# Running the tensor engine's window loop as a hardware loop instead of writing its instructions out

## The chip, the cores and the metric

The kernel runs on one core of a Trainium2 chip. The metric is the device time of one execution in microseconds. Three runs gave 2946.9, 2947.43 and 2947.66 us.

## What is computed

The input `x` is 2 x 2048 x 256 in float32. It is normalised (layer norm without gain) to `xn`. Two branches start from `xn`: a global attention with 16 heads of 16 dimensions, and a two-layer local transformer with windows of 128 tokens. They are multiplied.

```python
xn = _layernorm(x)
s = proj(softmax(q k^T * scale + spatial_bias) v) + layernorm(xn) * gamma + beta
h = xn
for l in range(2):                        # DEPTH
    q, k, v = split(shift_token(h) @ wqkv[l])            # 8 heads of 64
    q, k = rotary(l2norm(q) * q_scale), rotary(l2norm(k) * k_scale)
    h = h + local_attention(q, k, v) @ wo[l]             # this window and the one before
    t = layernorm(shift_token(h)) * ln_g + ln_b
    a, g = split(t @ w1[l] + b1[l]);  h = h + (a * gelu(g)) @ w2[l] + b2[l]
out = x + s * silu(h)
```

## The kernel before

Everything is written by hand with semaphores: each engine has one stream of instructions, `wait_ge` makes the next instruction of an engine wait, `then_inc` counts a semaphore up. A wait can ride on the instruction that follows it. Where two waits stand in a row, the first one needs a semaphore instruction of its own.

**First part**, to about 80 us: eight chunks of 512 tokens are normalised, turned and projected. The function `chunks` gives each engine this loop as a hardware loop (`Fori`) over pairs of chunks, three passes of it and then two chunks written out.

**Second part**, to about 1490 us: the global attention of 16 heads, written out on TensorE.

**Third part**, from about 1492 us: the local transformer. It goes over `NWIN` = 16 windows. In each window there are `ITEMS` = 4 items, that is 2 layers by B = 2 batches. The tensors of a window and of what it carries over stay in SBUF. For each item TensorE does this, in this order, with the work of the item after it (`k + 1`) put between:

1. `transpose_probs` (L1646), two halves. Each waits for `exp_done` of its half, from ScalarE (L981, L984).
2. `project(k + 1)` (L1579 and L1564), `spread_sums` (L1656), `weighted_values` (L1669), `project_o` (L1564).
3. `transpose_qk(k + 1)` (L1598). It waits for `k_turned` from GpSimd (L742) and for the two halves of `q_turned` from VectorE (L1232, L1239 before it).
4. `transpose_h` (L1598 on tile x1T). It waits for `x1_ready` from VectorE (L1300).
5. `project_v(k + 1)`, then the first half of `scores(k + 1)` (L1631).
6. `transpose_normed` (L1700). It waits for `hn_ready` from VectorE (L1316). Then the second half of the scores.
7. `hidden` (L1564, tile hnT), 88 matmuls, and `project_hidden` (L1564, tile pT), 48 matmuls. The latter waits for `gelu_done` and for `u_ready` of VectorE (L1327) at the tiles in `U_WAITS`, the last time before tile 4 of 6.
8. In the second layer alone: `project_heads` and `transpose_y` (L1744).

`spread_sums` waits for `widened` from GpSimd (L755) and then for `pT_kept` from ScalarE, two waits in a row.

ScalarE, VectorE, GpSimd and SyncE run the third part as a hardware loop: `items` gives item 0, then a `Fori` over `NWIN - 1` = 15 passes with four items in its body (`k` = 1, 2, 3 and 4, the last being the next window's first item), then three items. TensorE alone takes the same list from `written_out`, in which `i` is a Python number: all 15 passes stand in its stream, and each wait is against a constant. In a hardware loop a value like `at(i, k)` is a register, and the engine's stream holds an instruction to compute it wherever it is a new one.

```python
def at(i, k, n=1, per=1):
    return i * (ITEMS * per) + (k * per + n)
```

Of the kernel before, what the change touches and what calls it, by code (L numbers as in the profile page):

```python
# [53 lines left out]
NWIN = N // WINDOW  # L54
# [17 lines left out]
ITEMS = LAYERS * B  # L72
# [15 lines left out]
def build(nc, x, wqkT, wvT, wpT, b_proj, gamma, beta, centers, centersT, wqkv, qk_gain, qk_gain_swapped, rotary,  # L88
# [9 lines left out]
    with ExitStack() as top:  # L98
        def sem(name):
            return top.enter_context(nc.semaphore(name))  # L100
# [179 lines left out]
        q_turned = sem("q_turned")  # L280
        k_turned = sem("k_turned")
        qkT_done = sem("qkT_done")
        qT_kept = sem("qT_kept")
        kT_kept = sem("kT_kept")
        v_kept = sem("v_kept")
# [2 lines left out]
        stats_seen = sem("stats_seen")  # L288
        peaks_done = sem("peaks_done")
        exp_done = sem("exp_done")  # L290
        rows_added = sem("rows_added")
        inv_rows = sem("inv_rows")
        pT_done = sem("pT_done")
# [10 lines left out]
        var_done = sem("var_done")  # L304
        rstd_done = sem("rstd_done")
        hn_ready = sem("hn_ready")
        hnT_done = sem("hnT_done")
        hnT_kept = sem("hnT_kept")
        w1_done = sem("w1_done")
# [24 lines left out]
        def at(i, k, n=1, per=1):  # L334

            return i * (ITEMS * per) + (k * per + n)

        def parts_of(k):
            return (k // B) % LAYERS, k % B

        def lanes(b):
            return 4 * b
# [8 lines left out]
        def places(n):  # L351

            first = 0 if n == 0 else LH // 2
            return range(first, first + LH // 2)
# [4 lines left out]
        def final_of(i, k):  # L359

            return i * B + k % B

        def items(engine):

            yield 0, 0, True
            with engine.Fori(0, NWIN - 1) as i:
                for k in range(1, ITEMS + 1):
                    yield i, k, True
            for k in range(1, ITEMS):
                yield NWIN - 1, k, k < ITEMS - 1  # L370

        def written_out():

            yield 0, 0, True
            for i in range(NWIN - 1):
                for k in range(1, ITEMS + 1):
                    yield i, k, True
            for k in range(1, ITEMS):
                yield NWIN - 1, k, k < ITEMS - 1

        def chunks(engine):

            with engine.Fori(0, NCHUNK // 2 - 1) as it:
                for u in range(2):
                    yield it * 2 + u, it, u, True, True
            for u in range(2):
                yield NCHUNK - 2 + u, NCHUNK // 2 - 1, u, u == 0, False
# [1026 lines left out]
        def _(pe):  # L1414
# [153 lines left out]
            def project(i, k, n):  # L1568

                l, b = parts_of(k)  # L1570
                if n == 1:
                    if l == 0:
                        pe.wait_ge(x_window[b], i * 16 + (16 * (k // ITEMS) + 16))
                    pe.wait_ge(x2_ready, at(i, k))
                for f in range(2):
                    out, tokens = banks[:, lanes(b) + n, :], xT[:, l, b, f, 1 - f:1 - f + WINDOW]
                    weights = wqkv_sb[:, l, f, n * INNER:(n + 1) * INNER]
                    if n == 1:
                        last = nc.tensor.matmul(out, tokens, weights, start=(f == 0), stop=(f == 1))  # L1579
                    else:  # L1580
                        last = in_halves(out, tokens, weights, start=(f == 0), stop=(f == 1))
                last.then_inc(qk_ready, 1)
# [11 lines left out]
            def turn_rows(b, at_col, tile):  # L1594

                for r in range(2):
                    rows = slice(r * LD, (r + 1) * LD)
                    last = nc.tensor.transpose(banks[:, lanes(b) + 1 + r, at_col:at_col + LD],  # L1598
                                               tile[rows], ident[rows, rows])
                return last  # L1600

            def transpose_qk(i, k):

                l, b = parts_of(k)
                if l == 0:
                    pe.wait_ge(y_kept, final_of(i, k) + (B * (k // ITEMS) + 1))
                pe.wait_ge(k_turned, at(i, k))
                for j in range(NPAIR):
                    turn_rows(b, j * LD, turned[:, b, 1, j * P:(j + 1) * P])
                for j in range(NPAIR):  # L1610
                    if j % 2 == 0:
                        pe.wait_ge(q_turned, at(i, k, j // 2 + 1, 2))
                    last = turn_rows(b, D + j * LD, turned[:, b, 0, j * P:(j + 1) * P])
                last.then_inc(qkT_done, 1)

            def scores(i, k, n):
                l, b = parts_of(k)
                if k == 0 and n == 0:
                    pe.wait_ge(k_zeroed, 1)
                if n == 0:  # L1620
                    pe.wait_ge(kT_kept, at(i, k))
                    pe.wait_ge(qT_kept, at(i, k))
                    pe.wait_ge(squares_done, at(i, k, 2, 2))
                else:
                    pe.wait_ge(v_kept, at(i, k))
                for j in range(NPAIR // 2):
                    for r in range(PAIR):
                        p = places(n)[j + r * (NPAIR // 2)]
                        rows = slice(r * LD, (r + 1) * LD)
                        col = (p % 2) * 2 * WINDOW  # L1630
                        last = nc.tensor.matmul(banks[:, lanes(b) + p // 2, col:col + 2 * WINDOW],  # L1631
                                                qT[rows, b, head_at(p) // 2, :], kT[rows, l, b, head_at(p) // 2, :],
                                                start=True, stop=True)
                last.then_inc(scores_done, 1)

            def transpose_probs(i, k, n):

                b = k % B
                first = places(n)[0]
                pe.wait_ge(exp_done, at(i, k, n + 1, 2))  # L1640
                for p in places(n):
                    for c in range(2):
                        col = ((p - first) * 2 + c) * LD
                        for r in range(2):
                            rows = slice(r * LD, (r + 1) * LD)
                            last = nc.tensor.transpose(banks[:, lanes(b) + first // 2 + r, col:col + LD],  # L1646
                                                       masked[rows, b, p, c * P:(c + 1) * P], ident[rows, rows])
                last.then_inc(pT_done, 1)
# [37 lines left out]
            def transpose_h(i, k):  # L1686

                l, b = parts_of(k)
                pe.wait_ge(x1_ready, at(i, k))
                for f in range(2):  # L1690
                    last = turn_rows(b, f * LD, x1T[:, l, b, f, 1 - f:1 - f + WINDOW])
                last.then_inc(h_done, 1)

            def transpose_normed(i, k):
                b = k % B
                pe.wait_ge(hn_ready, at(i, k))
                for f in range(2):
                    for r in range(2):
                        rows = slice(r * LD, (r + 1) * LD)
                        last = nc.tensor.transpose(banks[:, lanes(b) + 1 + 2 * r, D + f * LD:D + (f + 1) * LD],  # L1700
                                                   hn[rows, b, f * P:(f + 1) * P], ident[rows, rows])
                last.then_inc(hnT_done, 1)
# [48 lines left out]
            project_v(0, 0)  # L1751
            for n in range(2):
                scores(0, 0, n)
            for i, k, more in written_out():
                for n in range(2):
                    transpose_probs(i, k, n)
                if more:
                    project(i, k + 1, 1)
                spread_sums(i, k)
                weighted_values(i, k)  # L1760
                if more:
                    project(i, k + 1, 0)
                project_o(i, k)
                if more:
                    transpose_qk(i, k + 1)
                transpose_h(i, k)
                if more:
                    project_v(i, k + 1)
                    scores(i, k + 1, 0)
                transpose_normed(i, k)  # L1770
                if more:
                    scores(i, k + 1, 1)
                hidden(i, k, range(FULL, FULL + 4))
                hidden(i, k, range(2))
                hidden(i, k, range(FULL + 4, SHARED + 1))
                hidden(i, k, range(2, FULL))
                project_hidden(i, k)
                if is_final(k):
                    project_heads(i, k)
                    transpose_y(i, k)  # L1780
# [81 lines left out]
```

## Time and profile before

| | |
|---|---|
| median of three runs | 2947.43 us |
| the profiled execution | 2946.9 us |
| its span, first to last instruction | 2945.1 us |
| mean granted TensorE clock | 0.993 |
| TensorE matmuls busy | 2904.8 us, 99% |
| VectorE busy | 2326.0 us, 79% |
| ScalarE busy | 2270.9 us, 77% |
| GpSimd busy | 1109.4 us, 38% |
| instruction fetches of queue q8 | 350, 5.73 MB |

PE is TensorE's matmul side and PEld its weight loads, which overlap. DVE is VectorE, ACT is ScalarE, POOL is GpSimd. The ends of matmuls are modelled, so a busy PE can hide a short wait. Semaphore, register and branch instructions are not counted as busy on any engine. The clock is the share of TensorE's full speed that was granted.

### The profile page before, as it was taken

How to read it: one execution, taken by the hardware profiler on the slowest of the kernel's cores; microseconds unless marked ns; L12 is line 12 of the kernel's file. 1: busy time of each engine (PE TensorE's matmuls, PEld its weight loads, DVE VectorE, ACT ScalarE, POOL GpSimd, SP SyncE). 2: the span in 40 equal slices, each digit the busy share in tenths (PEclk: the TensorE clock that was granted, in tenths of full speed). 3: DMA queues.
4: the chain of work that ended last, by engine and by line, in shares of the span. 5: the costliest groups of instructions: out<-in, count | busy, mean ns of one | idle time of the engine just before them, and what ended most of it. 6: DMA issues, size and time to landing. Idle time of an engine off the chain costs nothing.

```text
span 2945.1 us, 109762 instructions
## 1 busy us (share of the span) xinstructions
PE 2904.8 (99%) x44672; PEld 1911.8 (65%) x44672; DVE 2326.0 (79%) x4219; ACT 2270.9 (77%) x4379; POOL 1109.4 (38%) x1835
## 2 busy tenths in 40 slices
PE   8999999999999999999989999999999999999998
PEld 4455555555555555555557777777777777777776
DVE  8888988888888888888857677677777667767675
ACT  4599999999999999999966666666666666666664
POOL 5411121122122211211145555555555554655554
PEclk9899999999999999999999999999999999999999
DMA  7631111111111111111121111111111111111110
GB/s 232 213 112 39 49 49 42 45 49 49 38 49 49 45 38 49 49 43 44 44 66 41 32 37 32 46 45 36 33 38 36 46 45 34 32 36 41 46 43 5
DMA packets 157345, 154.42 MB, mean 52 GB/s; under 512 B 17794, under 2 KB 130946, under 8 KB 156930
## 3 DMA queue, kind: packets, MB, share of 16 engines
q1 hardware_dynamic: 156930, 148.15, 16.0%
q8 instruction: 350, 5.73, 0.8%
q14 instruction: 65, 0.53, 0.1%
HBM read 89.37 MB, written 58.72 MB: 50 GB/s over the span
## 4 chain that ended last, share of the span: by engine, by line
PE 95%; DVE 3%; issue 1%; ACT 1%; SPq 0%; DMA 0%; POOL 0%; DVEq 0%; POOLq 0%; ACTq 0%
PE banks L1564 29%; PE banks L1500 15%; PE banks L1462 15%; PE banks L1517 15%; PE banks L1631 4%; PE banks L1579 4%; PE banks L1669 4%; PE banks L1598 3%; PE banks L1646 3%; PE banks L1656 1%; PE banks L1487 1%; DVE xn L1101 1%; DVE pair_max L1157 0%; DVE xn L1091 0%; DVE rest L1108 0%
## 5 line engine op out<-in xcount | busy, mean ns | idle before, releaser
L1157 DVE TENSOR_REDUCE pair_max<-banks 128x1 f32<-128x1024 f32 x1024 | 1219.8, 1222 | 146.2 <-PE banks L1462 116.2
L925 ACT ACTIVATE probs<-banks 128x512 f32<-128x512 f32 x2048 | 1158.4, 598 | 65.1 <-PE banks L1500 5.3
L1500 PE MATMUL banks<-q_aug,k_aug 98*32 98x512 bf16 x8192 | 1145.6, 381 | 0.8 <-ACT probs L925 0.4
L1462 PE MATMUL banks<-k_aug,q_aug 96*32 96x512 bf16 x8192 | 820.8, 383 | 5.2 <-ACT v_all L892 3.3
L1517 PE MATMUL banks<-probs,v_cur 128*32 128x256 f32 x8192 | 797.2, 378 | 0.2
L1500 PEld LDWEIGHTS banks<-q_aug,k_aug 98*32 98x32 bf16 x8192 | 392.9, 95 | 198.1 <-ACT probs L925 5.7
L1517 PEld LDWEIGHTS banks<-probs,v_cur 128*32 128x32 f32 x8192 | 367.1, 110 | 166.6 <-ACT acc_sb L906 0.8
L654 POOL TENSOR_SCALAR row_max<-pair_max 128x1 f32<-128x1 f32 x508 | 131.2, 280 | 888.3 <-DVE pair_max L1157 888.3
L1462 PEld LDWEIGHTS banks<-k_aug,q_aug 96*32 96x32 bf16 x8192 | 310.9, 97 | 218.3 <-DVE pair_max L1157 10.8
L1564 PE MATMUL banks<-hnT,w_sb 128*64 128x128 f32 (+1 forms) x5632 | 323.9, 275 | 0.9 <-ACT hnT L1008 0.9
L1564 PEld LDWEIGHTS banks<-hnT,w_sb 128*64 128x64 f32 (+1 forms) x5632 | 308.5, 137 | 25.0 <-ACT hnT L1008 25.0
L949 ACT ACTIVATE masked<-banks 128x512 f32<-128x512 f32 x128 | 76.5, 598 | 298.6 <-DVE masked L1222 263.9
L728 POOL TENSOR_TENSOR norms<-norms,half_power 128x4 f32<-128x4 f32 (+1 forms) x192 | 232.4, 1220 | 178.7 <-DVE norms L1254 178.7
L1267 DVE CUSTOM_DVE_ANT_0 masked<-banks,mask,norms 128x256 f32<-128x256 f32 x512 | 212.4, 482 | 56.4 <-PE banks L1631 56.4
L1564 PE MATMUL banks<-wqkv_sb,xT 128*64 128x512 f32 x1024 | 246.5, 602 | 0.0
L1245 DVE TENSOR_REDUCE norms<-masked 128x8 f32<-128x512 f32 x128 | 87.2, 681 | 167.5 <-ACT masked L949 167.5
L1564 PE MATMUL banks<-pT,w_sb 128*64 128x128 f32 x3072 | 179.6, 273 | 0.0
L1564 PEld LDWEIGHTS banks<-pT,w_sb 128*64 128x64 f32 x3072 | 169.2, 137 | 1.7
L993 ACT COPY pT<-banks 128x1024 f32<-128x1024 f32 x128 | 123.3, 1015 | 55.5 <-PE banks L1646 55.5
L1327 DVE SCALAR_TENSOR_TENSOR pT<-banks,b_sb,pT 128x128 f32<-128x128 f32 (+1 forms) x384 | 113.1, 344 | 56.5 <-PE banks L1564 56.4
L755 POOL TENSOR_TENSOR oT<-row_sums,one 128x512 f32<-128x512 f32 x64 | 66.5, 1038 | 204.9 <-DVE row_sums L1285 204.9
L1564 PEld LDWEIGHTS banks<-oT,wo_sb 128*64 128x64 f32 x2048 | 115.9, 137 | 37.3 <-DVE oT L1292 19.8
(144 smaller groups left out, 4033.5 us busy)
## 6 DMA issues: line engine op xcount, KB each, us to landing
acc_scratch<-acc_sb SPq DMA_DIRECT2D x128, 256.0 KB, 2.4
heads_win<-acc_scratch SPq DMA_DIRECT2D x512, 64.0 KB
q_aug<-q_parts SPq DMA_DIRECT2D x192, 64.0 KB, 2.2
k_aug<-k_parts SPq DMA_DIRECT2D x192, 64.0 KB, 2.2
q_parts<-parts SPq DMA_DIRECT2D x16, 384.0 KB, 3.1
k_parts<-parts SPq DMA_DIRECT2D x16, 384.0 KB, 4.0
x_in<-in_x SPq DMA_DIRECT2D x10, 512.0 KB, 4.9
xT_scratch<-xnT SPq DMA_DIRECT2D x8, 512.0 KB, 5.3
```

The costliest lines, as they stand in the source:

```text
L654: last = nc.gpsimd.tensor_scalar(row_max[:, q:q + 1], pair_max[:, group % 2, q, 0:1], pair_max[:, group % 2, q, 1:2], None, ALU.max)
L728: nc.gpsimd.tensor_tensor(norm, norm, half_power[:, 0:last - first], ALU.pow).then_inc(inv_norms, 1)
L925: nc.scalar.activation(probs[:, step % PRING, :], banks[:, ring(h, use), :], ACT.Exp, scale=SCALE).then_inc(prob_ready, 1)
L993: nc.scalar.copy(pT[:, b, first:first + LH // 2].rearrange("p h c (r t) -> p r (h c) t", r=2), banks[:, lanes(b) + first // 2:lanes(b) + f ...
L1157: nc.vector.tensor_reduce(pair_max[:, group % 2, q, half:half + 1], banks[:, 4 + 2 * (t % 2):6 + 2 * (t % 2), :], AX.XY, ALU.max).then_inc ...
L1267: last = nc.vector.tensor_tensor_reduce(masked[:, b, p, :], banks[:, lanes(b) + p // 2, col:col + 2 * WINDOW], mask[:], norms[:, b, head_a ...
L1462: last = nc.tensor.matmul(banks[m:m + CT, 4 + t % 4, :], q_aug[0:TERM_ROWS, b, q * P + m:q * P + m + CT], k_aug[0:TERM_ROWS, b, kq * BANK: ...
L1500: last = nc.tensor.matmul(banks[m:m + CT, ring(h, use), :], k_aug[0:AUG, b, kb * P + m:kb * P + m + CT], q_aug[0:AUG, b, qc * CHUNK:(qc + ...
L1517: last = nc.tensor.matmul(banks[CT * g:CT * g + VW, 3, cols], v_cur[:, b, first + g, :], probs[:, (group * KB + first + g) % PRING, cols], ...
L1564: last = nc.tensor.matmul(out[first:first + size], stationary[:, first:first + size], moving, start=start, stop=stop)
L1579: last = nc.tensor.matmul(out, tokens, weights, start=(f == 0), stop=(f == 1))
L1631: last = nc.tensor.matmul(banks[:, lanes(b) + p // 2, col:col + 2 * WINDOW], qT[rows, b, head_at(p) // 2, :], kT[rows, l, b, head_at(p) // ...
```

## The change

The function `written_out` is removed and TensorE takes its items from `items(nc.tensor)`, as the other engines do: a `Fori` of 15 passes with four items in its body. The waits inside are then against registers. Beside that, TensorE's stream gets seven semaphore increments per item: one in each half of `transpose_probs` (`exp_seen`), three in `transpose_qk` (`turns_seen`), one in `transpose_h` (`x1_seen`) and one in `transpose_normed` (`hn_seen`). Each stands behind a wait, so that the wait rides on it and not on the weight load that follows. Nobody waits for these four semaphores. The order of the work and all other instructions stay as they are.

```diff
@@ sems @@
+        turns_seen = sem("turns_seen")
+        x1_seen = sem("x1_seen")
+        exp_seen = sem("exp_seen")
+        hn_seen = sem("hn_seen")
@@ items and written_out @@
-        def written_out():
-
-            yield 0, 0, True
-            for i in range(NWIN - 1):
-                for k in range(1, ITEMS + 1):
-                    yield i, k, True
-            for k in range(1, ITEMS):
-                yield NWIN - 1, k, k < ITEMS - 1
@@ transpose_qk @@
                 pe.wait_ge(k_turned, at(i, k))
+                nc.tensor.sem_inc(turns_seen, 1)
                 for j in range(NPAIR):
                     turn_rows(b, j * LD, turned[:, b, 1, j * P:(j + 1) * P])
                 for j in range(NPAIR):
                     if j % 2 == 0:
                         pe.wait_ge(q_turned, at(i, k, j // 2 + 1, 2))
+                        nc.tensor.sem_inc(turns_seen, 1)
@@ transpose_probs @@
                 pe.wait_ge(exp_done, at(i, k, n + 1, 2))
+                nc.tensor.sem_inc(exp_seen, 1)
@@ transpose_h @@
                 pe.wait_ge(x1_ready, at(i, k))
+                nc.tensor.sem_inc(x1_seen, 1)
@@ transpose_normed @@
                 pe.wait_ge(hn_ready, at(i, k))
+                nc.tensor.sem_inc(hn_seen, 1)
@@ the order of the third part @@
-            for i, k, more in written_out():
+            for i, k, more in items(nc.tensor):
```

## Rows read from the trace of the kernel before

**Rows 1.** The page, busy share by engine, then of time slices.

```profile
span 2945.1 us, 109762 instructions
...
PE 2904.8 (99%) x44672; PEld 1911.8 (65%) x44672; DVE 2326.0 (79%) x4219; ACT 2270.9 (77%) x4379; POOL 1109.4 (38%) x1835
...
PE   8999999999999999999989999999999999999998
...
PEclk9899999999999999999999999999999999999999
...
```

**Rows 2.** The page, the chain that ended last, by engine.

```profile
...
PE 95%; DVE 3%; issue 1%; ACT 1%; SPq 0%; DMA 0%; POOL 0%; DVEq 0%; POOLq 0%; ACTq 0%
...
```

**Rows 3.** The chain in order of time, 2000 to 2100 us: start us, us, what.

```profile
...
2002.63 0.44 PE banks L1656 x4
...
2008.43 1.18 PE banks L1598 x20
...
2013.58 8.51 PE banks L1564 x144
...
2022.46 1.14 PE banks L1646 x29
...
2059.34 7.62 PE banks L1564 x136
2066.97 1.16 PE banks L1646 x32
...
2070.04 0.54 PE banks L1656 x4
...
2088.72 1.23 PE banks L1646 x32
...
```

**Rows 4.** Busy time by stretch: start:end and length, engines (instructions), clock, DMA.

```profile
...
core 0: us, PE busy (x) PEld busy (x) DVE busy (x) ACT busy (x) POOL busy (x), PEclk, DMA share, GB/s
...
1494.00:1500.00 6.00, 2.98 (x19) 0.99 (x18) 4.59 (x11) 1.05 (x2) 4.70 (x4) 0.89 0.60 193
1500.00:1506.00 6.00, 6.00 (x31) 2.77 (x29) 1.04 (x3) 1.81 (x4) 1.99 (x2) 0.54 0.50 135
...
1530.00:1618.70 88.70, 88.70 (x1201) 67.53 (x1199) 62.82 (x186) 57.14 (x125) 45.26 (x54) 1.00 0.11 32
2000.00:2088.70 88.70, 88.70 (x1196) 67.35 (x1190) 62.79 (x185) 57.16 (x123) 48.55 (x55) 1.00 0.13 39
...
```

**Rows 5.** DMA queues of the whole run, and the smallest transfer's landing time.

```profile
...
q8 instruction: 350, 5.73, 0.8%
...
lng_sb<-in_ln_gain SPq DMA_DIRECT2D x1, 2.0 KB, 2.0
...
```

**Rows 6.** All DMA queues listed from 1700 to 2800 us: packets, MB, share.

```profile
...
q1 hardware_dynamic: 72237, 40.37, 12.3%
q8 instruction: 117, 1.92, 0.7%
issues: line engine op xcount, KB each, median us to landing
...
```

**Rows 7.** TensorE in the first stage: start us, us, engine, line, operation.

```profile
...
36.22 3.62 PE L1449 MATMUL banks<-wv_sb,xnT 128*128 128x256 f32 x16
39.68 3.60 PE L1431 MATMUL banks<-xnT,wqk_sb 128*128 128x512 f32 x8
43.29 1.10 PE L1423 MATMUL banks<-ident,xn 128*128 128x128 f32 x8
...
```

**Rows 8.** All engines around one item: start us, us, what, idle time before.

```profile
...
2006.72 1.04 POOL L742 TENSOR_TENSOR pT<-pT,norms 128x512 f32<-128x512 f32 x1 [0.82 <-DVE pT L1239]
...
2008.12 0.76 DVE L1232 TENSOR_TENSOR pT<-pT,masked 128x256 f32<-128x256 f32 x2
...
2008.36 0.91 PE L1598 MATMUL banks<-ident,pT 64*128 64x64 f32 x16
2008.79 0.42 DVE L1300 TENSOR_TENSOR x1T<-banks,xT 128x256 f32<-128x256 f32 x1
...
2009.26 0.20 PEld L1598 LDWEIGHTS banks<-ident,x1T 64*128 64x128 f32 x4
...
2011.54 0.54 DVE L1316 TENSOR_SCALAR hn<-banks,fmv 128x256 f32<-128x256 f32 x1 [0.67 <-POOL fmv L763]
2012.15 0.36 PEld L1700 LDWEIGHTS banks<-ident,hn 64*128 64x128 f32 x4
...
2020.91 0.19 ACT L984 ACTIVATION_READ_ACCUMULATOR masked<-masked,npeak 128x1 f32 x1
...
2021.41 0.19 ACT L984 ACTIVATION_READ_ACCUMULATOR masked<-masked,npeak 128x1 f32 x1
...
2022.39 0.83 PE L1646 MATMUL banks<-ident,masked 64*128 64x64 f32 x19
...
```

**Rows 9.** The same around an item without the final steps.

```profile
...
2064.39 1.12 DVE L1327 SCALAR_TENSOR_TENSOR pT<-banks,b_sb,pT 128x128 f32<-128x128 f32 x4 [0.78 <-PE banks L1564]
...
2067.17 0.19 ACT L984 ACTIVATION_READ_ACCUMULATOR masked<-masked,npeak 128x1 f32 x1
...
2068.84 1.04 POOL L755 TENSOR_TENSOR oT<-row_sums,one 128x512 f32<-128x512 f32 x1
...
2069.93 0.42 PEld L1656 LDWEIGHTS banks<-ident,oT 128*128 128x128 f32 x4 [0.72 <-POOL oT L755]
...
```

**Rows 10.** The end of a window's last body item and the next start.

```profile
...
2085.93 2.79 PE L1564 MATMUL banks<-pT,w_sb 128*64 128x128 f32 x48
...
2086.15 1.12 DVE L1327 SCALAR_TENSOR_TENSOR pT<-banks,b_sb,pT 128x128 f32<-128x128 f32 x4 [0.72 <-PE banks L1564]
...
2088.65 1.30 PE L1646 MATMUL banks<-ident,masked 64*128 64x64 f32 x32
...
```

**Rows 11.** TensorE's waits as the third part begins.

```profile
...
1492.68 1.96 PE L1579 MATMUL banks<-wqkv_sb,xT 128*128 128x512 f32 x4 [1.05 <-DVEq L1202]
...
1499.53 1.25 PE L1598 MATMUL banks<-ident,pT 64*128 64x64 f32 x16 [3.02 <-POOL pT L742]
...
1508.56 0.71 PE L1646 MATMUL banks<-ident,masked 64*128 64x64 f32 x16 [1.68 <-ACT masked L981]
1510.54 0.71 PE L1646 MATMUL banks<-ident,masked 64*128 64x64 f32 x16 [1.26 <-ACT masked L984]
...
```

## The prediction

> **What bounds the kernel now.** First the page: matmuls are busy 99% of the span, and from the second slice on nearly every slice is at 9 tenths, with the clock near full [rows 1]. The chain that ended last lies on TensorE for 95% [rows 2]. So no other engine's time can be the bound; the question is only whether TensorE's own stream gets holes. Then the stretches: a window of the third part takes 88.7 us, and in it the matmul side is busy all 88.70 us, with 1201 matmuls and 1199 weight loads [rows 4]. VectorE is busy 62.8 us of it, ScalarE 57.1, GpSimd 45 to 49. The chain in order of time passes through TensorE alone; an item with the final steps takes some 22.6 us, one without 21.75 (from 2066.97 to 2088.72) [rows 3]. What is added to TensorE here is added to the end, unless a wait that is there anyway takes it up.
>
> A busy TensorE hides short waits, as the ends of matmuls are modelled. So I compared the ends of producers with the next weight load. `x1_ready`: VectorE ends at 2008.79 + 0.42 = 2009.21, the weight load of x1T starts at 2009.26 [rows 8]. This wait binds, though the page counts it as busy. `k_turned`: GpSimd ends at 2007.76, TensorE comes at 2008.36, 0.6 us later. `exp_done`, second half: in an item with final steps ScalarE ends at 2021.60, TensorE starts the first half only at 2022.39, so it has room; in an item without them ScalarE ends at 2067.36 [rows 9], and TensorE started its 32 transposes at 2066.97 and needs 1.16 us for them, so it reaches the second half at about 2067.5, within 0.2 us. `hn_ready`: VectorE ends at 2012.08, the load starts at 2012.15, behind scores matmuls that are still running.
>
> **The change, part by part.** Four parts; nothing of the arithmetic changes.
>
> *The back-edge.* Fifteen passes give 14 jumps back; the last falls through. Does a jump cost by itself? In the first part TensorE already runs a hardware loop. Across its back-edge, from the pair 36.22 + 3.62 to 39.68, there is no hole [rows 7]: a jump to instructions that are at hand costs nothing that shows. The body here is larger: 1201 + 1199 instructions in a window without waits and registers [rows 4]. TensorE's instructions come by DMA: 350 fetches of 5.73 MB in all [rows 5], 16.4 KB each; 89344 matmuls and loads over 350 is 255 instructions per fetch. A body of 2400 is 9.4 fetches. The loops of VectorE, ScalarE and GpSimd turn 12 times between 1700 and 2800 us, and no fetch of theirs (queue q14) is listed there, while q8 has 117 [rows 6]. So a short body stays in an engine's memory. The longest of those shows 186 counted instructions [rows 4]; no row shows a body of 2400 that is held, or one that is not. I take it as not held, since it is over ten times the largest that is seen to be.
>
> Then each jump goes to instructions that have to be fetched. The price, from both sides: a fetch occupies its DMA engine for 0.8% x 16 x 2945.1 / 350 = 1.08 us [rows 5]; the smallest transfer, 2 KB, lands 2.0 us after its issue [rows 5]. So 1.08 us is the least, and 2.0 + 1.08 = 3.1 us the most for one. I take 3.1, since a fetch is a transfer like the others and has to be asked for. Against that stands what is queued on TensorE when its sequencer meets the jump. The body ends in `project_hidden`, 48 matmuls in 2.79 us [rows 10]; its last wait, before tile 4 of 6, is for VectorE, which is done at 2087.27 [rows 10]. Cover is between 0 and 2.79 us. I take what follows the last wait, 16 of 48 matmuls, 0.93 us. What is left is 3.1 - 0.93 = 2.2 us for each, and over 14 jumps it is 31 us; the ends are 0 and 3.1 x 14 = 43.
>
> Rule weighed: the Trainium skill, "Runtime: NRT & Kernel Launch", section "Instruction fetch mechanics", gives TensorE 2048 instructions of its own memory, and says that a taken branch to outside the current two pages "forces a DMA fetch of the target page before execution can continue". By it 2400 is not held, and the rule speaks against this change, as the rows do less surely. "Advanced Engine Details and Errata", section "Engine Queue Depths", gives TensorE 64 entries. By that, an estimate, cover would be 64 x 2.79 / 96 = 1.9 us, what is left 1.2 us, and the jumps 17 us in place of 31.
>
> *The seven increments.* Inside the loop they are 28 in a window. The waits are the same, but the sequencer stops at them, so nothing behind is queued until they are met: behind `x1_seen` stand the x1T transposes, `project_v` and scores, for which VectorE's statistics and ScalarE's copies wait; behind `exp_seen` the transposes and `project`; behind `turns_seen` the q and k transposes, for which ScalarE's copies wait; behind `hn_seen` the other scores and `hidden`. The latency itself: `widened` is already such a wait, alone ahead of another. GpSimd ends at 2068.84 + 1.04 = 2069.88, the load starts at 2069.93 [rows 9], 0.05 us as for x1T. So the first instruction comes no later. The ones behind it come one by one: these four transposes take 0.54 us in the chain there, and 0.44 where they were not held up [rows 3]. So 0.1 us where the wait binds. It binds for x1 in each item (4 in a window) and for the second half of the exponentials in items without final steps (2): 6 x 0.1 x 15 = 9 us. The rest have cover: `k_turned` 0.6 us, the first half of the exponentials more than a microsecond, `hn_seen` the running scores, the late half of q the wait for x1 that follows it. If all cover were gone it is 28 x 0.1 x 15 = 42 us; below it is 0.
>
> *Waits against registers.* Each new value costs a register instruction in the sequencer. I cost it at nothing: it stands ahead of its wait and is hidden by the matmuls already queued. The first part does the same without a hole [rows 7]. If that cover were gone, it would show in each item in the same places as the increments, and be inside their 42 us. *Shorter code.* TensorE's stream loses 14 of 15 bodies. Nothing waits for code now: in [rows 4] there is no hole for it. Gain 0.
>
> *Sum.* 31 + 9 = 40 us on the profiled execution's 2946.9 us (span 2945.1 and 1.8 us around it): 2987 us. The median of the runs, 2947.43, is 0.5 us from it, which changes nothing.
>
> **The rivals.**
>
> *B, the jump is free.* The body is held after all, or 2.79 us of cover is fully there and the fetch short. For it: the first part's loop, the loops of the other engines. Against it: the body's size. Then only the increments count, 0 to 9 us: 2947 to 2956 us. This is the side of "not slower"; it decides when a fetch takes less than the cover and the six binding waits per window are absorbed by later ones. 0.18, of it 0.13 within 0.2% and 0.05 slower.
>
> *C, the hole also costs clock.* After the 3.02 us wait at 1499.53 the granted clock was 0.54 over the next 6 us, and 0.89 in the 6 us stretch that holds the wait; after waits of 1.68 and 1.26 us it stayed 1.00 [rows 4, 11]. 0.54 is near the lower of the two levels, 1.2 GHz against 2.4. A hole of 3 us or more would then cost 6.00 x 0.46 = 2.8 us beside itself. (3.1 + 2.8) x 14 + 9 = 92 us: 3039 us. It decides from a hole of between 1.7 and 3.0 us on. For it: a second fetch that is under way when the jump comes would add 1.08 us. Against it: TensorE was busy before and after, which it was less around 1499. 0.17.
>
> *D, faster.* Holding the sequencer back or less fetch traffic could let something else come earlier; no row shows what, as TensorE has no hole in a window. 0.05, below 2941 us.
>
> **How the numbers follow.** A, my forecast, has 0.60, between about 2956 and 3025. A measurement of this kernel can tell some 0.2%, 6 us, from no change. Slower: 0.60 + 0.17 + 0.05 = 0.82; within 0.2% 0.13; faster 0.05. The range starts at 2953, where "within 0.2%" ends, and leaves 0.18 below; above, it takes in C up to 3060 and leaves a little. A's own range is 2965 to 3025.
>
> **What would show it.** Fetches of q8: if the body is not held, about as many as now, 350 or some more; if held, 14 bodies of 9.4 drop out, near 220. Holes of about 2 us on TensorE, once in about 91 us, before the first transposes of L1646, put down to no engine, and none elsewhere; the window at 91 us for 88.7. Clock at 1.00 behind each hole (C: near 0.5). The wait for x1T with the load still 0.05 us behind VectorE. `L1646` 32 transposes at 1.25 for 1.16 us. I am wrong if a fetch is far from 3.1 us, if more than one page has to be there before TensorE goes on, if the body is held, or if the added waits hold up more than the six per window.

## The result, and the profile after

The changed kernel takes 3028.05 us (four runs, 3026.17 to 3032.94) against 2947.18 us before: a ratio of 1.0276, with a 95% interval of 1.0259 to 1.0294. That is 81 us slower, where 40 us were forecast. The profiled execution, at 3017.29 us, was shorter than these four; its span is 3015.5 us, 70.4 us more than before.

The page of the changed kernel, with the lines that answer to [rows 1, 2, 5]:

```profile
span 3015.5 us, 110749 instructions
...
PE 2933.3 (97%) x44672; PEld 1934.0 (64%) x44672; DVE 2325.8 (77%) x4219; ACT 2270.7 (75%) x4379; POOL 1109.1 (37%) x1835
...
PE   8999999999999999999999999999999999999998
...
PEclk9899999999999999999999999999999999999999
...
q8 instruction: 372, 6.09, 0.8%
...
PE 91%; DVE 3%; ACT 3%; issue 3%; SPq 0%; DMA 0%; POOL 0%; ACTq 0%; POOLq 0%; DVEq 0%
...
```

TensorE's busy share falls from 99% to 97%. VectorE, ScalarE and GpSimd are busy for the same time as before to 1 us. Fetches of q8 are 372 for 350: the stream is shorter, and the body is fetched again in each pass. Now the view of waits, TensorE from 1530 to 2960 us (us in total, times, longest):

```profile
...
PE banks L1643 <- issue: 42.0, 14, 3.2
```

Fourteen waits of 3.0 us, one for each jump, all before the first transposes of `transpose_probs` and put down to nobody. In time they look like this; the first row is the last work ahead of the jump, the second the last that the transposes need from ScalarE:

```profile
...
1806.22 2.79 PE L1558 MATMUL banks<-pT,w_sb 128*64 128x128 f32 x48
...
1809.23 0.19 ACT L978 ACTIVATION_READ_ACCUMULATOR masked<-masked,npeak 128x1 f32 x1
...
1811.88 1.21 PE L1643 MATMUL banks<-ident,masked 64*128 64x64 f32 x32 [2.87 <-issue]
...
```

ScalarE was done at 1809.42 and TensorE's queue was empty at 1809.0; the transposes begin at 1811.88. Before, the same matmuls passed into the transposes without a hole [rows 10].

The starts of `transpose_probs` along the chain show the rest. The kernel before needs 89.23 us for a window, from the same start to the same start, in this row and 2088.72 of [rows 3]. The 88.7 us of the prediction were the length of the stretch that [rows 4] was asked for, and not of a window.

```profile
...
1999.49 1.23 PE banks L1646 x32
...
```

In the changed kernel, start us and us, in a window where the clock stayed full:

```profile
...
1811.88 1.21 PE banks L1643 x32
...
1833.67 1.32 PE banks L1643 x32
...
1856.83 1.14 PE banks L1643 x32
...
1879.80 1.14 PE banks L1643 x29
...
1904.24 1.21 PE banks L1643 x32
...
```

and in a window in which it fell:

```profile
...
1998.50 1.97 PE banks L1643 x32
...
2023.23 1.32 PE banks L1643 x32
...
2046.39 1.14 PE banks L1643 x32
...
2069.37 1.14 PE banks L1643 x29
...
```

The first window takes 92.36 us (1811.88 to 1904.24), 3.13 more than before. The hole at its end is 2.72 us, and 0.41 us is left for the increments:

```profile
...
1904.24 1.21 PE L1643 MATMUL banks<-ident,masked 64*128 64x64 f32 x32 [2.72 <-issue]
...
```

The item behind the jump takes 21.79 us in the first (1811.88 to 1833.67) and 24.73 us in the second (1998.50 to 2023.23). The other items are the same in both: 23.16 and 22.97 us. The view by stretches says why (columns as in [rows 4]):

```profile
...
1811.88:1904.40 92.52, 89.80 (x1209) 68.68 (x1211) 63.15 (x186) 57.58 (x124) 48.51 (x55) 1.00 0.13 37
1905.90:1909.30 3.40, 3.40 (x8) 1.56 (x6) 0.00 (x0) 1.57 (x3) 0.00 (x0) 0.50 0.00 0
1909.30:1998.00 88.70, 86.27 (x1166) 66.25 (x1164) 63.15 (x186) 55.22 (x122) 48.15 (x55) 1.00 0.13 39
1998.00:2004.90 6.90, 6.40 (x40) 3.87 (x40) 0.05 (x1) 2.52 (x3) 0.39 (x1) 0.51 0.01 2
...
```

After ten of the fourteen holes the clock was granted at 0.50, the lower level (1.2 of 2.4 GHz), for 3.4 or 6.8 us. A stretch of 6.8 us costs 2.9 us. One of 3.4 us costs 1.7 us, as in the item from 1904.24 to 1927.71. The mean clock of the profiled execution is 0.986 against 0.993: (1 - 0.986) x 3015.5 - (1 - 0.993) x 2945.1 = 22 us. The four runs had 0.980 to 0.982, by the same working some 12 to 18 us more of it, and they are 9 to 16 us longer.

The length of the hole does not decide it alone: in this execution the clock fell behind holes of 2.72 and 2.76 us and stayed full behind one of 3.04.

### The profile page after: what moved, and what is told of

It reads as the page before. It is cut to its first block, busy times and chain, and to the rows that moved or that the text cites. A ratio compares the mean times of both kernels' runs of the same rounds, so it can differ in the third digit from the quotient of the medians.

```text
span 3015.5 us, 110749 instructions
## 1 busy us (share of the span) xinstructions
PE 2933.3 (97%) x44672; PEld 1934.0 (64%) x44672; DVE 2325.8 (77%) x4219; ACT 2270.7 (75%) x4379; POOL 1109.1 (37%) x1835
## 4 chain that ended last, share of the span: by engine, by line
PE 91%; DVE 3%; ACT 3%; issue 3%; SPq 0%; DMA 0%; POOL 0%; ACTq 0%; POOLq 0%; DVEq 0%
PE banks L1558 26%; PE banks L1494 15%; PE banks L1456 15%; PE banks L1511 15%; PE banks L1573 5%; PE banks L1627 4%; PE banks L1666 4%; PE banks L1592 3%; PE banks L1643 3%; PE banks L1653 1%; ACT masked L978 1%; PE banks L1481 1%; DVE xn L1095 1%; ACT pT L1014 1%; ACT L978 1%
## 5 line engine op out<-in xcount | busy, mean ns | idle before, releaser
L1573 PE MATMUL banks<-wqkv_sb,xT 128*128 128x512 f32 x256 | 144.3, 691 | 1.0 <-DVEq L1196 1.0
```

## The experiments

**1. The increments alone** (incs_only): `written_out` stays, the seven increments are added. Each difference is shown against the changed kernel, in part.

```diff
...
-            for i, k, more in items(nc.tensor):
+            for i, k, more in written_out():
```

> The order stays written out, only the seven increments per item are added; no jump and no register. Theory 1, where most of the added 0.85 us per window outside hole and clock is the increments' (windows with a full clock take 92.6 us after the change against 88.7, and their hole is 3.0 us): 16 x 0.6 to 0.9 = 10 to 14 us over before, 2957 to 2961. Rival: the increments are free and the rest of the window is the restart behind the jump: 2945 to 2949. The clock should stay at 0.993 either way.

Measured: 2952.71 us against 2947.27, 1.0019 (1.001 to 1.0028): 5.4 us, between the two expectations (the first rested on a window of 88.7 us, which is 0.5 us too short). The starts along the chain:

```profile
...
2114.62 1.14 PE banks L1652 x30
...
2123.47 1.27 PE banks L1601 x20
...
2137.59 1.14 PE banks L1652 x32
...
2181.13 1.32 PE banks L1652 x32
...
2204.29 1.14 PE banks L1652 x28
...
```

`transpose_qk` and `transpose_h` together take 1.27 us for the 1.18 of [rows 3]: 0.09 us more in each item, for `x1_seen`. This is where it arises, before and with the increments:

```profile
...
2009.27 0.34 PE L1598 MATMUL banks<-ident,x1T 64*128 64x64 f32 x4
...
```

```profile
...
2123.84 0.42 DVE L1303 TENSOR_TENSOR x1T<-banks,xT 128x256 f32<-128x256 f32 x1
...
2124.37 0.23 PEld L1601 LDWEIGHTS banks<-ident,x1T 64*128 64x128 f32 x4
2124.40 0.34 PE L1601 MATMUL banks<-ident,x1T 64*128 64x64 f32 x4
...
```

VectorE ends at 2009.21 before and at 2124.26 here. The first matmul comes 0.06 us behind it before and 0.14 us here, and the four take 0.34 us in both. So the increment delays the first instruction, and those behind it lose nothing.

One `transpose_probs` in a window takes 1.32 for 1.23 us. That makes 5 x 0.09 = 0.45 us in a window and 7 us in all, for 6.8 us between the two profiled spans (2951.9 and 2945.1) and 5.4 us between the medians. The items last 22.97 us (2114.62 to 2137.59) and 23.16 us (2181.13 to 2204.29), as those without a jump do in the changed kernel. So registers in the waits cost nothing that shows, and all of the loop's cost lies at its jump and in the clock behind it.

**2. Fewer jumps** (three_windows): a body of three windows, 4 jumps.

```diff
...
+            with nc.tensor.Fori(0, (NWIN - 1) // 3) as i3:
+                for w in range(3):
+                    for k in range(1, ITEMS + 1):
+                        yield i3 * 3 + w, k, True
```

> A body of three windows (12 items), 5 passes: 4 jumps in place of 14, everything else as after the change. Theory 1 (each jump costs a hole of 3.0 us and, in two thirds of the cases, some 6.8 or 3.4 us at half clock): the jumps' share, about 14 x 5 = 70 us, falls to 20, so 2947 + 20 + 10 = 2970 to 2980. Rival (the cost is in each item, by increments and registers): hardly below 3028.

Measured: 2979.15 us, 1.011 (1.0094 to 1.0125), inside the range of theory 1. Off the increments, 26 us over 4 jumps: 6.6 us each. The holes are 4.0 us here:

```profile
...
PE banks L1653 <- issue: 16.1, 4, 4.1
...
```

The cost goes with the jumps, and each is dearer than the 5.4 us of the changed kernel, (81 - 5.4) / 14. The clock fell behind all four.

**3. Another place for the jump** (cut_in_project): same work in the same order; the body begins behind `project(k + 1, 0)`. `head` is an item's steps to there, `tail` the rest.

```diff
...
+            head(0, 0, True)
+            with nc.tensor.Fori(0, NWIN - 1) as i:
+                for k in range(ITEMS):
+                    tail(i, k, True)
+                    head(i, k + 1, True)
...
```

> Same instructions, increments and jumps as after the change; the loop is turned so that its jump stands behind project(k + 1, 0), eight matmuls of 512 columns of 0.23 us each, and not behind the 128-column matmuls of project_hidden. Theory 1 (the jump takes 3.9 us in the sequencer, and what is queued in front of it covers a part; now 0.9 us of it, a queue of some 24 to 64 instructions): 24 instructions here are worth 2.1 us, 64 are worth 3.4 us, so the hole shrinks from 3.0 to between 0.5 and 1.8 us and the clock stays full: 14 x 1.2 + 10 = 2960 to 2985. Rival (cover doesn't depend on what stands in front of the jump): 3020 to 3030.

Measured: 2987.04 us, 1.0136 (1.012 to 1.0151). That is 41 us less than the changed kernel, as theory 1 said and the rival did not, but 2 us above its range, and the hole is longer than the 0.5 to 1.8 us that it gave. Waits of TensorE, and then the jump in time:

```profile
...
PE banks L1558 <- issue: 33.0, 14, 2.6
...
```

```profile
...
1695.93 1.89 PE L1558 MATMUL banks<-wqkv_sb,xT 128*64 128x512 f32 x8
1700.16 1.97 PE L1558 MATMUL banks<-oT,wo_sb 128*64 128x128 f32 x32 [2.35 <-issue]
...
```

The holes are 2.1 to 2.6 us, and the mean clock is 0.994. It fell behind two of the fourteen, one the shortest of these holes and the other the longest.

The trace has a record of each jump, from the time when TensorE's sequencer meets it to the time when it goes on. The jump takes 4.2 to 4.7 us here against 3.6 to 4.1 in the changed kernel, so what is covered is 2.2 us for 0.9. In the trace 16 matmuls and 14 or 15 weight loads start while the jump is under way, at both places. At the old place they are short and last until 1.14 us after it was met, at the new one until 2.42 us; a further 0.3 us passes from the jump's end to the next matmul. So some 30 instructions lie in front of TensorE when its sequencer meets the jump, and what they are worth depends on how long each is. In the body of 1944 of experiment 4, with longer matmuls ahead of the jump, they are 17 to 19; what sets the number is open. The Trainium skill, Advanced Engine Details and Errata, section Engine Queue Depths, has 64 for TensorE. By it the cover would have been 1.9 us at the old place, an estimate, and the measured 0.9 us decides against it.

**4. Does a body fit** (whole_written, whole_loop_1736, whole_loop_2136, whole_loop_1944)? Matmuls of two halves of weights become one. whole_written is the kernel before with this alone, without loop and increments.

```diff
...
-                        last = in_halves(banks[0:width, ...], w1_sb[...], hnT[:, b, f, :],
+                        last = at_once(banks[0:width, ...], w1_sb[...], hnT[:, b, f, :],
...
+            def at_once(out, stationary, moving, start, stop):
+                return nc.tensor.matmul(out[0:stationary.shape[-1]], stationary, moving, start=start, stop=stop)
```

> The kernel before, with matmuls that were two halves of 64 columns of weights now one of up to 128 (project, project_v, project_o, hidden, project_hidden, project_heads): same arithmetic, some 31% fewer TensorE instructions in the third part. It is the base for the three loop kernels. If a whole costs what its two halves cost side by side (project with 128 columns takes 1.91 us for 4, with 64 columns 1.87 for 8), the time is that of before, 2940 to 2955.

> The changed kernel with the same wholes: its loop body is 1736 TensorE instructions instead of 2487. Theory 1 (a jump is dear only because its target is no longer in the engine's instruction memory): if that memory holds 1736, q8 drops by some 14 bodies of 6.8 fetches, no hole of 3 us and no half clock, and the time is that of whole_written plus 5 us for the increments. Rival (every jump back over a body in the third part costs 3.9 us, whatever its size): whole_written plus 60 to 80 us, and q8 as many as whole_written has.

> Wholes in hidden alone: a body of 2136 instructions. The Trainium skill, Runtime: NRT & Kernel Launch, section Instruction fetch mechanics, gives 2048; by it this body does not fit and its jumps cost what they did, whole_written plus 60 to 80 us. If the memory is larger, it fits: plus 5 us, and q8 drops by over a hundred.

> Wholes in hidden and project_hidden: a body of 1944 instructions. By the 2048 of that page it fits: whole_written plus 5 us. If blocks of 256 ahead of the running one push out the loop's start early, it does not, and it is plus 60 to 80 us like 2136.

Measured: whole_written 2966.74 us (1.0068, 1.0054 to 1.0082), whole_loop_1736 2981.27, whole_loop_1944 3029.22, whole_loop_2136 3085.39. Wholes are dearer than halves by 20 us in all, against the expectation. The bodies of 1944 and 2136 mix the forms, so their own written-out time isn't known, and their totals can't be laid against the expectations; their holes and fetches are what tells. From 1700 to 2800 us, q8 of the body of 1736 (packets, MB, share) and its waits from 1530 us on:

```profile
...
q8 instruction: 1, 0.02, 0.0%
...
```

```profile
...
PE banks L1647 <- issue: 4.5, 1, 4.5
```

and the same of the body of 1944:

```profile
...
q8 instruction: 111, 1.82, 0.7%
...
```

```profile
...
PE banks L1647 <- issue: 44.7, 14, 4.5
```

The body of 1736 is fetched in its first two passes: the first jump misses and leaves the one hole of 4.5 us, the blocks come once more until 1703.6 us, and then the body is held. Why the first pass alone did not leave it held is open. From the second jump on there is no hole; a jump takes 0.21 us in the sequencer, under the queued matmuls. The kernel stands 14.5 us above whole_written, 12.7 us by the profiled spans: 5 to 7 for the increments, 4.5 for the hole and 1.7 for 3.4 us of half clock behind it. That is 11 to 13 us; the expectation had 5, as it had no missed jump.

The bodies of 1944 and 2136 are fetched in each pass. That of 2136 has two holes in each pass, of 3.8 and 2.0 us in the mean, and the clock fell for 6.8 us behind all fourteen. This settles rival B for the changed kernel: its 2487 do not fit. The Trainium skill, Runtime: NRT & Kernel Launch, section Instruction fetch mechanics, gives TensorE room for 2048 instructions. 1944 is less than that and was not held, so by the trace the room for these loops ends between 1736 and 1944. Whether it depends on where the body lies in its blocks was not tried.

**5. Where the blocks lie** (after_shifted, cut_shifted, cut_aligned). TensorE's instructions are fetched in blocks of 16.4 KB [rows 5], some 255 instructions by the prediction's count, before they run. In cut_in_project such a sequential fetch starts 0.1 to 0.6 us after the jump is met, and the fetch of the jump's target, from 1.0 us on, meets it or follows it at once; in the changed kernel it was over before the jump. The body of 1944 has both cases: behind four of its fourteen jumps such a fetch starts 0.8 to 1.2 us after the jump is met, and they take 4.9 to 5.4 us; the other ten take 3.6 to 4.2. To change it on purpose, the blocks were moved by 96 instructions.

```diff
...
+            for _ in range(96):
+                nc.tensor.sem_inc(shifted, 1)
             pe.wait_ge(pool_const, 2)
...
```

> The changed kernel with 96 semaphore increments at the very start of TensorE's stream, where it waits 9.3 us for its first input anyway. They cost nothing there; they move the whole stream by 96 instructions against the blocks of 256 in which it is fetched. In the changed kernel the fetch ahead starts 5.3 us before the jump is met, is over by then, and the jump takes 3.6 to 4.1 us. Theory 1 (a fetch ahead that is under way at the jump makes it longer): moved by 96, the block's edge comes some tens of instructions before the jump, the fetches collide, the jump takes 4.4 to 5 us, the hole is 3.6 to 4 and the clock falls behind more of them: 3040 to 3055. Rival (where the blocks lie doesn't matter): 3026 to 3033, as the changed kernel.

> cut_in_project with the same 96 increments at the start. There the fetch ahead starts 0.1 to 0.4 us after the jump is met and the jump takes 4.2 to 4.7 us. Theory 1: moved by 96, the edge comes well before the jump, the fetches no longer meet, the jump takes 3.8 us, the hole is 1.6 in place of 2.3: 14 x 0.7 = 10 us less, 2976 to 2980. Rival (where the blocks lie doesn't matter): 2985 to 2989.

Measured: after_shifted 3044.68 us (1.0334, 1.0317 to 1.0351) and cut_shifted 3011.68 us (1.0219, 1.0202 to 1.0236). First, the increments were not free. TensorE's first matmuls, in the changed kernel and then shifted:

```profile
...
9.39 1.97 PE L1417 MATMUL banks<-ident,xn 128*128 128x128 f32 x8 [9.39 <-DVE xn L1085]
...
```

```profile
...
15.61 1.94 PE L1420 MATMUL banks<-ident,xn 128*128 128x128 f32 x8 [15.61 <-issue]
...
```

They stand 0.15 us apart on TensorE, and delay the start by 6.2 us. With that taken off, after_shifted is 10 us over the changed kernel. Its waits:

```profile
...
PE banks L1646 <- issue: 56.5, 14, 4.4
```

14 holes of 4.0 us for 3.0, as theory 1 said; the jumps take 4.6 to 5.3 us, and the clock fell behind all fourteen. cut_shifted went against both expectations: with the 6.2 us taken off it is 18 us over cut_in_project, where theory 1 had 10 us less. No fetch ahead comes between the jump and its target there, and the jumps do take less, 3.4 to 4.2 us but for one of 4.5. But there are two holes in each pass:

```profile
...
1705.82 1.03 PE L1561 MATMUL banks<-wqkv_sb,xT 128*64 128x512 f32 x4
1708.54 1.63 PE L1561 MATMUL banks<-oT,wo_sb 128*64 128x128 f32 x25 [1.68 <-issue]
1711.58 0.65 PE L1561 MATMUL banks<-oT,wo_sb 128*64 128x128 f32 x7 [1.41 <-issue]
...
```

The first is shorter, 1.7 us in the mean, as theory 1 said. Then TensorE runs 25 matmuls and stops for 1.41 us: the target lay close to the end of its block, and in the trace the fetch of the next block starts only at 4.2 to 5.6 us after the jump was met, when the sequencer goes on. 43.4 us of holes in all against 33.0 explain 10 of the 18 us. Longer stretches of half clock, 10.2 us against 6.8 in the loop and 6.8 against 3.4 behind it, are worth some 3 more; the rest stays open.

So another kernel moved the blocks by 160, with 80 small transposes at the start in place of increments.

```diff
...
+            for _ in range(80):
+                nc.tensor.transpose(banks[0:LD, 7, 0:LD], ident[0:LD, 0:LD], ident[0:LD, 0:LD])
...
```

> cut_in_project with 80 transposes of the identity into an unused bank at the start of TensorE's stream, 160 instructions, where it waits for its first input; they are extra work that nothing reads. They move the blocks so that neither edge is near: the fetch ahead of the jump should be over some 190 instructions before it, and the target has almost a whole block behind it (cut_shifted had only 25 of the 32 matmuls of project_o there and then a second hole of 1.4 to 1.7 us). Theory 1 (a jump takes 3.8 us if no other fetch is under way, and one hole if the target's block is long enough): 14 holes of 1.6 us, 23 us in all against 33 in cut_in_project and 43 in cut_shifted, no second holes, 2975 to 2980. Rival (the gain of moving the edge is chance): holes of 2.3, 2985 to 2989.

Measured: 2975.32 us, 1.0097 (1.0081 to 1.0114).

```profile
...
PE banks L1560 <- issue: 21.7, 14, 1.7
...
```

14 holes of 1.55 us, jumps of 3.4 to 3.9 us, mean clock 0.995, and no fall of it behind a jump. In seven of the fourteen the fetch ahead ended 0.3 to 0.6 us after the jump was met, and still before the target's began. Theory 1 holds, hole and total.

**6. Both at once** (cut_three): three windows in the body, jump behind `project(k + 1, 0)`.

```diff
...
+            with nc.tensor.Fori(0, (NWIN - 1) // 3) as i3:
+                for w in range(3):
+                    for k in range(ITEMS):
+                        tail(i3 * 3 + w, k, True)
+                        head(i3 * 3 + w, k + 1, True)
...
```

> cut_in_project with three windows in the body: 4 jumps behind project(k + 1, 0). If jump, cover, clock and increments simply add up: 2947 + 6 for the increments + 4 x 2.3 to 3.0 = 2962 to 2965, the least of the loops with halves. If each jump costs more the longer the body (7460 instructions in place of 2487; the jumps of three_windows took 4.7 to 5.0 us for 3.6 to 4.1), up to 2970.

Measured: 2959.66 us, 1.0043 (1.0026 to 1.006), 2 to 5 us under the expectation, as its jumps take only 3.4 to 3.8 us.

```profile
...
PE banks L1558 <- issue: 5.8, 4, 1.7
...
```

5.8 us of holes and 5.4 us for the increments make up the 13.1 us over before, but for 1.9 us. A jump over a body of 7460 costs no more than one over 2487: three_windows' jumps of 4.7 to 5.0 us fit the colliding fetches, as in all four a fetch ahead started 0.5 to 0.9 us after the jump was met. None of the loops beats the written-out kernel. A loop without the increments was not tried.

## Why the prediction was wrong

The direction was right, and so was the mechanism of the hole: the body is not held, and each of 14 jumps leaves a hole in front of L1646. The size was off by a factor of two, 81 us for 40. Two terms of the sum failed. The clock, which the forecast put at nothing, makes up about 33 of the 41 us that are missing; the fetch, taken at 3.1 us, makes up 11; the increments, taken too high, give back 4.

- *The clock, nothing in the sum.* This is the step that cost most. The prediction itself put the hole from which the clock falls between 1.7 and 3.0 us. Its 2.2 us lay between the two, and the sum took the full clock all the same. Against a fall it had only that TensorE was busy before and after. Measured, the holes were 3.0 us and the clock fell behind ten of fourteen: 22 us in the profiled execution. In the median of the runs some 33 us are left for it when holes and increments are taken off; by their mean clocks it would be 34 to 40. Had the hole been 2.2 us, the term would have been small: in cut_in_project, with holes of 2.1 to 2.6 us, the clock fell behind two of fourteen, 6.8 us at half clock in all.
- *The fetch, 3.1 us.* This term was mis-sized. In the trace the target's fetch ends 2.2 to 2.7 us after the jump is met, sooner than the 3.1 us. But the sequencer goes on only another 1.3 to 1.5 us later, 3.6 to 4.1 us in all. I took the end of the transfer for the end of the wait.
- *The cover, 0.93 us.* The number was right: a mean jump of 3.85 us less a hole of 3.0 us is 0.85 us, and 16 matmuls do start while the jump is under way. But that it is the last wait that sets them was luck: in cut_in_project, where other work stands ahead of the jump, they are 16 as well. What counts is how many instructions are queued and how long each is.
- *The hole, 2.2 us.* So it was 3.0 us: 42 us and not 31.
- *Rival C, 3039 us, with a chance of 0.17.* It is nearer than the forecast. Its 2.8 us for each fall of the clock is what the 6.8 us stretches cost. Its total is near partly by luck: it left out the cover, which made its hole 3.1 us, and it charged all fourteen jumps 2.8 us each.
- *The increments, 9 us.* 5.4 us. x1 binds in each item, and the exponentials in one item of a window, not in two. The 0.1 us for each was near the measured 0.09, but its reason was wrong: the first instruction behind the wait does come later, 0.14 us behind VectorE for 0.06, and the ones behind it are not slowed.
- *Registers 0, other engines 0, shorter code 0.* Confirmed: items without a jump last the same in the changed kernel and in experiment 1, and the other engines are busy for the same time.

Sum by measured terms for the profiled span: 42 + 22 + 7 = 71 us, and it is 70.4. For the median of the runs the sum can't be closed in this way, as their holes were not traced and the 33 us are what is left. Two terms that were priced apart are coupled: the longer hole also brought the clock down.

## What to carry to other kernels

On an engine that is the bound, count the instructions of a loop body before it is made a hardware loop. In this case a body of 1736 was held and its jumps were free once it was; one of 1944 or more was not, and each jump took 3.4 to 5.4 us, less what was queued. If the code must be a loop, make the passes few, and put the jump behind the longest instructions. And look whether the hole is near the length at which the clock has fallen elsewhere in the same trace. If it is, put the clock into the sum with a share of the jumps, and not into a rival alone.

## What the runs showed that I had not expected

- A jump to instructions that aren't held takes 3.4 to 4.2 us on TensorE, with one of 4.5 us, and 4.2 to 5.4 us where a fetch ahead starts about when the jump is met or up to 1.3 us after it. One to instructions that are held takes 0.21 us.
- Only the target's block is fetched before TensorE goes on. With a target near its block's end there is a second hole, of 1.1 to 1.7 us in cut_shifted. The body of 2136 has second holes too, of 1.3 to 2.3 us.
- Semaphore increments in a row take 0.15 us each on TensorE: 96 of them delayed the start by 6.2 us. Between matmuls 28 in a window cost 0.45 us: 0.09 us where the wait in front of one binds, and nothing that shows elsewhere.
- With holes of 1.55 us the clock fell behind none of 14 jumps, with 2.4 us behind 2 of 14, with 3.0 us behind 10, with 4.0 us behind all 14 of after_shifted and all 4 of three_windows. The single hole's length does not decide it: in cut_in_project it fell behind the shortest, 2.06 us, and not behind twelve between 2.2 and 2.5.
